# A hardware loop over the batches in place of the unrolled bodies of the attention stage

### Which function is being tuned?

```python
x = x + 0.5 * ffn(layernorm(x))      # x: (4, 1024, 128)
x = x + attn(layernorm(x))
x = x + 0.5 * ffn(layernorm(x))      # same weights as the first

def attn(x, w_qkv, w_out):           # H = 16, Dh = 8
    q, k, v = split(einsum('bld,ed->ble', x, w_qkv))
    q, k = rope(q), rope(k)
    scores = einsum('blhd,bmhd->bhlm', q, k) / sqrt(Dh)
    out = einsum('bhlm,bmhd->blhd', softmax(scores), v).reshape(B, L, D)
    return einsum('bld,ed->ble', out, w_out)

def ffn(x, router_w, w1, b1, w2, b2):
    a = argmax(x @ router_w); p = softmax(x @ router_w)[a]
    return (gelu(x @ w1[a] + b1[a]) @ w2[a] + b2[a]) * p
```

### What was edited?

The loop over the first three batches becomes a hardware loop on every engine (TensorE, VectorE, ScalarE, GpSimd and SyncE): its body holds the four groups of one batch once, b is a register, and what depends on b (wait values, the batch index in addresses) is worked out from that register. The last batch stays written out. The order of the instructions with data work is the same.

```diff
     def bodies(f):
 
         def run(eng):
-            for b in range(B - 1):
+            with eng.Fori(0, B - 1) as b:
                 for u in range(NG):
                     f(eng, b, u, True, True)
             for u in range(NG):
                 f(eng, B - 1, u, u < NG - 1, u < NG - 2)
         return run
```

### What did one profiled run look like?

The page is one execution under the profiler, slowest core; times in us unless marked ns, Lnnn a source line. Parts: engine busy times, 40 slices in busy tenths (PEclk is TensorE's granted clock), DMA queues, the critical chain, the costliest instruction groups (busy, mean ns, idle before and its releaser), DMA issues. The chain is left out here.

```text
span 1157.6 us, 16107 instructions
## 1 busy us (share of the span) xinstructions
PE 1005.3 (87%) x5766; PEld 425.2 (37%) x5766; DVE 860.3 (74%) x1292; ACT 725.0 (63%) x1523; POOL 209.5 (18%) x274
## 2 busy tenths in 40 slices
PE   2569568689999999999999999999999998984990
PEld 2459534012233233232332323323233233343990
DVE  4747679897878878878888787887878875654772
ACT  1148547206777777777777777777777776752870
POOL 2472477300000000000000000000000000117255
PEclk9999888658999999999999999999999999995995
DMA  9835317901101012011010110102201000025444
GB/s 288 210 117 150 91 40 229 278 23 28 43 1 43 21 23 43 1 44 30 14 43 1 43 34 10 44 2 42 40 4 44 1 2 3 1 74 167 144 144 121
DMA packets 96776, 77.60 MB, mean 67 GB/s; under 512 B 14505, under 2 KB 79045, under 8 KB 96709
## 3 DMA queue, kind: packets, MB, share of 16 engines
q1 hardware_dynamic: 92613, 68.32, 22.4%
q0 software_dynamic: 4096, 8.40, 2.4%
HBM read 43.96 MB, written 31.06 MB: 65 GB/s over the span
## 5 line engine op out<-in xcount | busy, mean ns | idle before, releaser
L1088 DVE TENSOR_REDUCE maxima<-turn 128x1 f32<-128x1024 f32 x512 | 603.0, 1220 | 134.3 <-PE turn L1051 134.3
L1202 ACT ACTIVATE shared<-scores 128x512 f32<-128x512 f32 x1000 | 544.8, 595 | 232.4 <-PE scores L1131 231.8
L1131 PE MATMUL scores<-q_stacks,k_stacks 99*128 99x512 bf16 x1000 | 356.5, 387 | 5.8 <-ACT shared L1202 2.6
L1051 PE MATMUL turn<-k_stacks,q_stacks 96*128 96x512 bf16 x1024 | 324.7, 400 | 17.3 <-DMA k_stacks<-k_parts 7.9
L1143 PE MATMUL av<-shared,v_group 128*32 128x512 f32 x2048 | 273.4, 606 | 0.0
L1131 PEld LDWEIGHTS scores<-q_stacks,k_stacks 99*128 99x128 bf16 x1000 | 96.7, 97 | 358.4 <-ACT shared L1202 301.4
L1051 PEld LDWEIGHTS turn<-k_stacks,q_stacks 96*128 96x128 bf16 x1024 | 96.6, 99 | 142.4 <-DVE maxima L1088 40.1
L1306 POOL TENSOR_TENSOR maxima_negated<-zeros,maxima 128x32 f32<-128x32 f32 x16 | 4.0, 251 | 548.5 <-DVE maxima L1088 548.5
L374 POOL DMA_INDIRECT attn_tokens<-slots_out,slot_indices x64 | 64.6, 1009 | 72.9 <-DMA slots_out<-scratch 49.9
L257 POOL DMA_INDIRECT slots_in<-attn_tokens,slot_indices x64 | 64.5, 1007 | 64.4 <-DVE slot_indices L328 45.6
L590 PE MATMUL av<-shared 128*128 128x128 f32 x480 | 73.0, 275 | 0.1
(11 more groups left out here) (142 smaller groups left out, 681.0 us busy)
## 6 DMA issues: line engine op xcount, KB each, us to landing
q_stacks<-q_parts SPq DMA_DIRECT2D x16, 576.0 KB
k_stacks<-k_parts SPq DMA_DIRECT2D x48, 192.0 KB
scratch<-slots_in SPq DMA_DIRECT2D x20, 384.0 KB, 3.6
slots_out<-scratch SPq DMA_DIRECT2D x20, 384.0 KB, 2.6
q_parts<-shared SPq DMA_DIRECT2D x18, 256.0 KB, 4.1
q_parts<-attn_tokens SPq DMA_DIRECT2D x18, 256.0 KB, 5.1
slots_in<-zeros SPq DMA_DIRECT2D x2, 1920.0 KB, 13.3
shared<-in_L_ffn_w_dram SPq DMA_DIRECT2D x2, 1792.0 KB, 11.0
```

The costliest lines, as they stand in the source:

```text
L1051: last = pe.matmul(out[:, c * HALF:(c + 1) * HALF], m.qs[0:SHIFT, uu, h, qt * P:(qt + 1) * P], m.ks[0:SHIFT, uu, h, c * HALF:(c + 1) * HAL ...
L1088: dve.tensor_reduce(m.maxima[:, uu % 2, j:j + 1], src[:, :], AX.X, ALU.max).then_inc(turn_free, 1)
L1131: pe.matmul(bank, m.ks[0:KROWS, u, h, s * P:(s + 1) * P], m.qs[0:KROWS, u, h, c * HALF:(c + 1) * HALF], start=True, stop=True).then_inc(sc ...
L1202: act.activation(m.probs[:, s % 2, h, c * HALF:(c + 1) * HALF], score_bank(b, u, s, c, h)[0], ACT.Exp, scale=SCALE).then_inc(exp_done, 1)
```

### How long did it take before?

| | |
|---|---|
| median of 3 executions | 1159.74 us (1157.37 to 1159.82) |
| the profiled execution, its own time | 1159.82 us |
| its span in the profile | 1157.6 us |
| instructions in the profile | 16107 |
| busy: TensorE matmul / weight load | 1005.3 us (87%) / 425.2 us (37%) |
| busy: VectorE / ScalarE / GpSimd | 860.3 us (74%) / 725.0 us (63%) / 209.5 us (18%) |
| the twelve bodies of the change, about | 300 to 900 us of the span |

### What was expected?

The prediction took TensorE to bound the attention stage; 4 to 8 us for the two jumps plus 0 to 3 us for register work were put at about +6 us, 1166 us in all, with a range of 1158 to 1180 us.

### What happened to the run time?

Change in run time: +1.3%.

| | before | after |
|---|---|---|
| median | 1158.89 us (4 runs, 1157.37 to 1159.82) | 1170.97 us (4 runs, 1169.85 to 1176.79) |
| ratio | | 1.0134, 95% interval 1.0094 to 1.0175 |
| span of the profiled execution | 1157.6 us | 1168.5 us |
| instructions executed | 16107 | 18816 |

The kernel became slower, by 12.1 us in the medians and by 10.9 us between the two spans. The ratio is one of means, over all executions: it takes in three more after the change, of 1173.36, 1178.63 and 1179.43 us, and with them the seven have a mean of 1174.3 us, 15.5 us above that before. The two medians alone give 1.0104.

A forecast was written before the change was run, and what follows sets the result against it.

The forecast's parts named there:

- two jumps: Attention stage: jumps back some 190 us of work, instructions fetched again; 2 to 4 us each on TensorE, 4 to 8 us.
- register work: Attention stage: working out each wait value from registers on TensorE, expected to be hidden; 0 to 3 us.
- What bounds the stage: Attention stage: TensorE sets the pace, matmuls busy 188.4 of 190 us; only what comes between its instructions can matter.
- one or two fetches: At each jump back TensorE waits for one or two instruction fetches, small transfers of 1.5 to 2.1 us; 2 to 4 us.
- The jumps of the other engines: Attention stage: the other engines' jumps overlap TensorE's only in part; no separate size given.
- the jumps cost nothing: Rival, attention stage: the jumps' fetches are hidden as in the expert loops, time stays at 1160 us; within 0.2% had 0.27.
- an extra 50 ns on each half of a key tile: Rival, score tiles' wait for ScalarE: 50 ns more on each of 192 halves, 10 us, 1170 us; slower overall had 0.63.

### Why the prediction held, with one term too small

The prediction was about 6 us more, 1166 us in all. Its terms as it gave them, 4 to 8 us for two jumps and 0 to 3 us for register work, add up to 4 to 11 us. Measured were 12.1 us in the medians, 1170.97 us: inside its range of 1158 to 1180 us, and twice the change that it named.

**What bounds the stage: right.** The prediction said that TensorE sets the pace and that the change acts only through what it puts between TensorE's instructions. With the hardware loop on TensorE alone, and the four other engines written out, the kernel took 1172.58 us, as much as with the full change (1170.97 us); with the loop on the four others alone it took 1162.41 us, against 1159.60 us before.

**The main cause: TensorE's two jumps back to the head of a long body.** The prediction named them, at 2 to 4 us each and 4 to 8 us together. They cost 4.75 and 4.86 us, 9.6 us of the 10.9 us between the spans of the two profiled runs. At each jump TensorE stood idle for 3.1 us, and the profile names no engine or data transfer that it waited for. With one jump in place of two, a single such gap was left and the kernel took 1166.42 us, against 1159.60 us before.

**Why a jump stalls: its target is too far back and is fetched again.** The body has about 2,500 instructions on TensorE, by estimate: four groups hold about 1,050 matmuls and as many weight loads (1052 matmuls in 190 us), and about 400 more per turn came with the registers (17305 against 16107 executed instructions, over three turns, with the loop on TensorE alone). In a test with 4,800 instructions without data work at each of five places, loops with bodies of 300, 600 and 1,200 instructions paid 0.2 to 0.35 us a jump, and one with a body of 2,400 paid 3.7 us more than the same text without a loop. TensorE's instruction queue moved 1, 2 and 5 packets there for the three short bodies, one pass over their text, and 20 for the body of 2,400, two passes (19 for the text without a loop). In each of the five gaps of the attention stage that were traced (two after the change, two with the loop on TensorE alone, one with a single jump) it moved one packet 0.4 to 0.7 us after the idle time began. Over the whole kernel it moved 49 packets after the change, where before there were 41, although the program had become shorter. The kernel before with a tiny loop on TensorE at each of the two places of the real jumps took 1161.22 us, the same within its interval as 1159.60 us. What fills the gap is open in part: TensorE started again only 2.6 to 3.1 us behind that packet, and no row shows what it did in between. So the 3.1 us lie within the 2 to 4 us forecast for one or two fetches, but that they are made of transfers of 1.5 to 2.1 us isn't shown.

The Trainium skill, "Runtime: NRT & Kernel Launch", section "Instruction fetch mechanics", says that TensorE's instruction memory holds 2048 instructions, and that a taken branch to a target outside the current window of two pages makes the engine wait for the page to be fetched; the border measured here, between 1,200 and 2,400, agrees with the first. Pages of 16 KiB, 256 instructions each, are stated there too; by a window of two such pages the body of 1,200 would have stalled, and here it did not.

**The step that was mis-sized: what follows the stall.** The prediction priced a jump by its fetch alone and put TensorE's clock at nothing. The granted clock fell to 0.5, the 1.2 GHz level, for about 3.4 us at each jump: at the first as the idle time ended (468.1 to about 471.5 us), at the second 1.3 us after the work was back (666.0 to about 669.4 us). That costs another 1.6 and 1.75 us: 4.75 and 4.86 us less the 3.14 and 3.11 us of idle time. With the loop on TensorE alone the idle time was 3.44 us at the first jump, the clock fell in the middle of it and was low for the first 5.4 us of work, to about 471.6 us, and the two jumps cost 6.1 and 6.4 us. The fall needs no far jump. With idle times of 6.7 to 21.5 us made by near jumps, the clock fell too and the groups lost 2.1 to 4.6 us beyond the idle time. An idle time of 3.2 us in the projection stage, where TensorE waits for VectorE, was followed by a clock of 1.00 in the kernel before and of 0.50 in the kernel after; the clock fell at it in five of seven traces. The Trainium skill, "TensorE: Matmul & The Clock Gate", section "Part 1: The HAM clock gate (the "warmup" mystery)", says that an idle TensorE falls to 1.2 GHz and runs at that rate for a while after work returns; the trace agrees, with 0.51 granted over the three microseconds behind the first gap, though at the second gap the fall came only behind it.

**The jumps of the other engines: a smaller matter than foreseen.** The prediction added them as overlapping only in part. With the loop on them alone the two jumps cost 0.98 us and 0.66 us over a 47.80 us group, as TensorE waited for ScalarE, 0.11 us of that being the register work below; with TensorE's jump present nothing of theirs can be seen, since the two jumps cost no less without them.

**Register work: hidden on TensorE, not quite on VectorE.** The prediction expected it to be hidden, 0 to 3 us, as TensorE's rate in the expert stage is the same inside and outside a hardware loop. Of the two stretches of 8 us that it compared, the first runs partly in the loop as well, as the twelfth and last step that is written out starts at 78.49 us; the reading stands, since the steps follow each other every 1.00 to 1.01 us on both sides. The register work was 0.11 us a group, about 1.2 us in all, and not on TensorE: with constants on the other engines a group took 47.81 us, and with registers there 47.90 us. It sits on VectorE between the reciprocal and the multiply of line 1104, which started 0.40 us after the reciprocal before and 0.51 us after it with registers, and TensorE waits for that multiply.

VectorE before, and after (timeline):

```profile
511.37 0.36 DVE L1101 RECIPROCAL sum_recips<-turn 128x32 f32<-128x32 f32 x1 [0.75 <-PE turn L1067]
511.77 0.42 DVE L1104 TENSOR_TENSOR attn_tokens<-turn,sum_recips 128x256 f32<-128x256 f32 x1
```

```profile
516.23 0.36 DVE L1101 RECIPROCAL sum_recips<-turn 128x32 f32<-128x32 f32 x1 [0.75 <-PE turn L1067]
516.74 0.43 DVE L1104 TENSOR_TENSOR attn_tokens<-turn,sum_recips 128x256 f32 x1
```

**The two rivals.** One was that the jumps cost nothing, as those of the expert stages seem to. Those loops are short on TensorE (a turn has twelve steps of nine matmuls and nine weight loads), and bodies up to 1,200 instructions were fetched once; the body here is not. The other was an extra 50 ns on each half of a key tile, 1170 us in all. A group has 16 halves, which would have made 0.8 us, and a group grew by 0.11 us. That the time came out near those 1170 us is chance.

**Left open.** The medians differ by 12.1 us, the two profiled spans by 10.9 us and the means over all executions by 15.5 us; the seven executions after the change lie between 1169.85 and 1179.43 us, the four before between 1157.37 and 1159.82. A jump's cost differs from run to run (4.75 to 6.4 us in the traces of three kernels) with the length of the stall and of the low clock, and the clock falls in the projection stage in some traces and not in others. Both may be part of this scatter; it was not separated.

### What carries over to other kernels?

Before a written-out stage is folded into a hardware loop, count the instructions between the jump and its target on the engine that has no slack: on TensorE 1,200 went unnoticed and 2,400 cost 3.7 us. The packets of the instruction queue tell afterwards whether a body was fetched once or in every turn. Then add what the stall does to TensorE's clock; here that was another 0.5 to 0.85 of the idle time. The loops on the four engines with time to spare cost 2.8 us together. A loop on the bound engine wants a body short enough to stay, or no loop.

### What did the runs show of the hardware beyond that?

Waits that were already met took 108.6 ns an instruction on TensorE, one after another with nothing else between (521.22 us for 4,800, each made from two waits). That is about twice the 54 ns per matmul or weight load in the expert stage (74 and 74 in 8 us). A tiny loop around one such wait took about 0.37 us a turn, though a turn has only two instructions (16411 against 16107 executed, over 150 turns).
